# First self-attention stage: the normalisation's reciprocal and product stand at other places between the rounds of maxima

## What was changed

`normalise` is split in two. In the body the reciprocal moves from behind the second round of maxima to behind the fourth, and the product from there to behind the fifth. The third round and the layer norm's second step follow the second round directly.

```diff
-            def normalise(n, p):
+            def reciprocals(n, p):
                 dve.wait_ge(s.pv_done, G * (n + 1))
                 dve.reciprocal(rec[:, :], O[p][:, T:2 * T]).then_inc(s.recip_done, 1)
+
+            def normalise(n, p):
                 dve.wait_ge(s.recip_done, n + 1)
                 dve.tensor_tensor(out=oT[p][:, :], in0=O[p][:, 0:T], in1=rec[:, :], op=ALU.mult
                                   ).then_inc(s.heads_normed, 1)
...
                 steps[0]()
                 if nx:
                     maxima(n + 1, 1)
+                    maxima(n + 1, 2)
+                steps[1]()
+                if nx:
+                    maxima(n + 1, 3)
+                if has(n, -1):
+                    reciprocals(n - 1, 1 - p)
+                if nx:
+                    maxima(n + 1, 4)
                 if has(n, -1):
                     normalise(n - 1, 1 - p)
                 if nx:
-                    maxima(n + 1, 2)
-                steps[1]()
-                if nx:
-                    for i in range(3, NR):
-                        maxima(n + 1, i)
+                    maxima(n + 1, 5)
                     spread(n + 1)
...
             def epilogue():
+                reciprocals(B - 1, 1)
                 normalise(B - 1, 1)
                 final(B - 1, 1)
```

## What the kernel has to compute

```python
q = _heads(x @ Wq + bq)
k = _heads(x @ Wk + bk)
v = _heads(x @ Wv + bv)
att = jnp.einsum('bhqd,bhkd->bhqk', q, k) * scale
causal = jnp.tril(jnp.ones((T, T), bool))
att = jnp.where(causal[None, None], att, -jnp.inf)
y = jnp.einsum('bhqk,bhkd->bhqd', jax.nn.softmax(att, axis=-1), v)
...
return y @ Wp + bp
```

## Where the time went without the edit

| | |
|---|---|
| time, median of 3 runs | 2684.54 us (2682.8 to 2686.41) |
| the profiled execution's own time | 2682.75 us |
| its span | 2680.7 us |
| busy: PE / DVE / ACT / POOL | 1979.7 / 1676.9 / 941.6 / 1005.6 us |
| the stage's reductions, DVE L306, x192 | 123.7 us, mean 686 ns |
| idle time of DVE ahead of them, ended by PE | 74.7 us |
| the stage's reciprocals, DVE L318, x16 | 1745 / 1747 / 1758 ns least, median, most |

### One profiled run, no edit

How to read it: one execution, slowest core, us unless ns; L and a number is a source line. 1 busy time by engine, 2 the same in 40 slices (tenths; PEclk the granted TensorE clock), 3 DMA queues, 4 the chain that set the end, 5 groups by cost and what they waited for, 6 DMA issues and landing times. The chain is left out here.

```text
span 2680.7 us, 52921 instructions
## 1 busy us (share of the span) xinstructions
PE 1979.7 (74%) x17188; PEld 1291.8 (48%) x17188; DVE 1676.9 (63%) x4320; ACT 941.6 (35%) x1961; POOL 1005.6 (38%) x1781
## 2 busy tenths in 40 slices
PE   3888867739998677777757889887676222699856
PEld 1555544436665344444446566676443111466632
DVE  2666657754445566566523799637676766588659
ACT  0343323322221344444433444440232333355421
POOL 3334321020000377777853344462210445344310
PEclk9999978859999799999979799998788555699959
DMA  4000000000000010001000000000000000000000
GB/s 125 2 0 0 1 1 1 0 0 1 0 0 28 1 26 19 18 18 26 19 18 2 11 0 0 1 0 31 1 0 0 0 0 0 1 1 0 1 4 28
DMA packets 23690, 25.94 MB, mean 10 GB/s; under 512 B 4704, under 2 KB 19488, under 8 KB 23456
## 3 DMA queue, kind: packets, MB, share of 16 engines
q1 hardware_dynamic: 23584, 24.58, 3.6%
HBM read 13.04 MB, written 2.10 MB: 6 GB/s over the span
## 5 line engine op out<-in xcount | busy, mean ns | idle before, releaser
L980 DVE TENSOR_REDUCE negmax<-bank 128x2 f32<-128x512 f32 x256 | 164.4, 685 | 98.2 <-PE bank L1207 97.9
L1916 POOL TENSOR_TENSOR E<-E,recips 128x512 f32<-128x512 f32 x128 | 134.0, 1047 | 236.9 <-DVE recips L1875 236.7
L1068 POOL TENSOR_TENSOR prob<-prob 128x256 f32<-128x256 f32 x256 | 180.2, 739 | 0.0
L378 POOL TENSOR_SCALAR_AFFINE_SELECT prob<-prob 128x256 f32<-128x256 f32 x256 | 99.8, 408 | 205.9 <-ACT prob L419 205.9
L1128 ACT ACTIVATE prob<-bank 128x512 f32<-128x512 f32 x256 | 132.2, 602 | 118.0 <-PE bank L1230 118.0
L306 DVE TENSOR_REDUCE negmax<-bank 128x2 f32<-128x512 f32 (+1 forms) x192 | 123.7, 686 | 74.7 <-PE bank L480 74.7
L2059 PE MATMUL bank<-KX,xT 128*128 128x512 f32 x256 | 146.7, 658 | 19.7 <-ACT KX L1970 15.6
L160 POOL TENSOR_SCALAR veps<-mv 128x2 f32<-128x2 f32 x160 | 35.6, 222 | 322.2 <-DVE mv L191 319.7
L419 ACT ACTIVATE prob<-bank 128x384 f32<-128x384 f32 x256 | 106.3, 496 | 140.6 <-PE bank L506 140.6
L1062 POOL TENSOR_SCALAR_AFFINE_SELECT prob<-prob 128x256 f32<-128x256 f32 x256 | 99.2, 416 | 126.0 <-ACT prob L1128 121.8
L162 POOL TENSOR_TENSOR rstd<-veps,minus_half 128x2 f32<-128x2 f32 x192 | 137.3, 715 | 16.0
(11 more groups left out here) (345 smaller groups left out, 5272.1 us busy)
## 6 DMA issues: line engine op xcount, KB each, us to landing
shared<-recips SPq DMA_DIRECT2D x64, 128.0 KB, 3.2
out_x<-X SPq DMA_DIRECT2D x16, 128.0 KB, 1.8
row_tile<-in_rows SPq DMA_DIRECT2D x1, 1792.0 KB, 13.7
weights_first<-in_L_w SPq DMA_DIRECT2D x3, 512.0 KB, 5.7
sums<-Oraw SPq DMA_DIRECT2D x64, 16.0 KB, 1.7
ctxT<-in_ctxT SPq DMA_DIRECT2D x2, 256.0 KB, 9.3
weights_first<-in_L_w SPq DMA_DIRECT2D x2, 256.0 KB, 4.7
weights_second<-in_L_w SPq DMA_DIRECT2D x2, 256.0 KB, 3.2
```

The costliest lines, as they stand in the source:

```text
L378: pool.affine_select(out=b[:, 0:3:2, :], in_=b[:, 0:3:2, :], compare_op=ALU.is_ge, fill=0.0, base=0, pattern=[[0, 2], [1, P]], channel_mul ...
L980: dve.tensor_reduce(negmax[:, qt, :].rearrange("p (g j) -> p g j", g=G)[:, g0:g0 + 2, 2 * jp + odd], two_groups(bank), AX_X, ALU.max, nega ...
L1068: pool.tensor_tensor(out=exps[:, 0:T], in0=exps[:, 0:T], in1=exps[:, T:2 * T], op=ALU.add).then_inc(s.summed, 1)
L1916: pool.tensor_tensor(out=by_head(E[u]), in0=by_head(E[u]), in1=recips[u][:, :].unsqueeze(2).to_broadcast([P, HU, TC]), op=ALU.mult).then_i ...
```

## On the chip

The edit hardly moved the run time (-0.29%).

| | before | changed |
|---|---|---|
| median of 22 runs each, taken side by side | 2682.71 us (2678.32 to 2691.12) | 2676.49 us (2667.73 to 2685.05) |
| the profiled execution's own time / its span | 2682.75 / 2680.7 us | 2680.8 / 2678.8 us |
| DVE L306, mean, and idle time ahead ended by PE | 686 ns, 74.7 us | 683 ns, 69.5 us |
| a batch in the middle of the stage | 19.64 us | 19.13 us |

The ratio of changed to before is 0.9971, with a 95% interval of 0.9962 to 0.9980: 7.8 us less, 5.4 to 10.2 by the interval. (The two medians in the table lie 6.2 us apart; the text goes by the ratio.) The two profiled executions differ by only 1.9 us; why is shown further down. First the batch that answers to the earlier trace rows, in VectorE's timeline of the changed kernel.

A forecast was written before the change was run, and what follows sets the result against it. Latency between TensorE and VectorE was taken to bound the batch: 1.22 us gained less 0.77 to 0.85 given back, about 0.4 us times 14 batches, is 5.6 us, giving 2679.0 us, range 2675.5 to 2683.0.

The forecast's parts named there:

- latency between TensorE and VectorE bounds the batch: First self-attention stage, batch about 19.6 us: a round's matmuls wait until VectorE has reduced the round before.
- the fourth round starts 1.22 us earlier: Without reciprocal and product ahead of round three, round four's reduction starts near 206.45 instead of 207.67: 1.22 us gained.
- the fifth round holds the batch's end: Transposes of the batch after next wait for round five, forecast 0.37 to 0.45 us earlier; exponentials and last scores follow.
- the size of a batch's gain: Per batch, 1.22 us gained less 0.77 to 0.85 given back: about 0.4 us, times 14 is 5.6 us.
- the given-back term: Between rounds four and five, the reciprocal makes their starts 2.88 to 2.96 us apart, not 2.11: 0.77 to 0.85 lost.
- the product costs nothing ahead of the sixth round: Ahead of round six, the product takes 0.42 us in a gap of 1.37 us and costs nothing.
- something else might hold the fourth round: Without the 1.22 us gain, the reciprocal delays round five about 0.8 us in 14 batches: 2696 us; slower 0.06.

## Review

### Why the prediction was right in its direction and too small

The main cause first. The kernel became faster because VectorE's step for the product left the chain of rounds, in which TensorE and VectorE wait for each other. Before, the third reduction started 2.12 us behind the reciprocal's start: 1.78 until the product, which waits for the reciprocal, and 0.34 for the product. A reduction directly behind the reciprocal starts after 1.66 to 1.67 us. The product's own row before:

```profile
205.24 0.42 DVE L320 TENSOR_TENSOR oT<-bank,rec 128x256 f32<-128x256 f32 x1
```

So 0.46 us left the chain, and the reduction behind the reciprocal was 0.05 us shorter on top: 0.51 us in each of 14 batches. This was shown by moving the product alone, with the reciprocal left ahead of the third round: batches of 19.13 us, as with the whole change (19.64 before), and side by side 0.9977 of the time before against 0.9979 with the whole change. From the stage's first reduction to its last it took 300.2 and 300.1 us in two profiles, against 300.1 with the whole change. Moving the reciprocal brought nothing that these runs can show.

Point by point:

- That latency between TensorE and VectorE bounds the batch, and not the work of an engine: right. The work is the same, the batch is 0.51 us shorter, and with the reciprocal cut to one column (the other 255 are then not divided by their sums) it fell to 18.44 us.
- That the fourth round starts 1.22 us earlier once reciprocal and product no longer stand ahead of the third: right, 1.22 measured.
- That the reciprocal, now between the fourth and the fifth round, gives 0.77 to 0.85 us of it back: just too much, 0.76 measured. The lower end took 1.67 us from the reciprocal's start to the next reduction, and 1.66 was measured; the upper end took the reciprocal's whole 1.75, but a VectorE instruction that waits for nothing starts some 0.08 us before the one ahead of it has ended in the records.
- That the fifth round holds the batch's end: right. It started 0.46 us earlier (forecast 0.37 to 0.45), and the next batch 0.51. In all five kernels of this case the next batch starts 9.74 to 9.81 us behind the fifth round when the clock does not fall.
- **The step that failed** is the size of a batch's gain, 1.22 us less the 0.77 to 0.85 given back, taken as "about 0.4 us times 14 is 5.6 us". A batch gained 0.51 us, and the stage 7.2, in which one batch at its end gained 0.59. Of the 0.1 us that was missing, half is the given-back term (the fifth round started 0.46 us earlier, and the middle of the forecast was 0.41). The other half is a term that the prediction put at nothing, the length of the fifth round's first reduction: 629 ns behind the reciprocal instead of 682, so that the transposes start 0.69 us after it and not 0.74. No row of before had a reduction directly behind a reciprocal.
- That the product costs nothing ahead of the sixth round: right, 1.05 us of idle time stayed behind it.
- That something else might hold the fourth round, and the kernel then takes 2696 us: this did not happen, as the 1.22 us shows. A slowdown was near by another way that the prediction didn't name. With reciprocal and product both ahead of the fifth round, TensorE waited 1.21 us for the transposes, its granted clock fell in 9 of 13 batches of the one profiled execution, and the kernel took 1.0037 of the time before.
- The forecast of 2679.0 us lies 2.5 us above the median of 2676.49, which is inside the range. Its change was 5.5 us against 7.8 by the ratio of 0.9971 (5.4 to 10.2 by its interval); the batches at full clock account for 7.2 of these. The rest is not assigned: one batch of the kernel before lost 1.4 us to a fall of the clock, which no batch did in two profiles of the changed kernel, but one profile doesn't show how often this happens. The level had a second error: the forecast was taken off 2684.54 us, a median of three runs, and in the 22 runs beside the changed kernel the kernel before took 2682.71. From there, 2679.0 is a gain of only 3.7 us.
- The prediction's picture, 1.22 us gained and about 0.8 given back, sums correctly but hides what does it. Put as what stands between one round and the next, it is simpler: the reciprocal is on the chain at both places, and the product only before.

### What to carry to other kernels

Where two engines hand a bank back and forth, list what stands between each round and the next, and compare each piece with the idle gap at that place. A gap hides a piece only up to its length: 1.37 us hid the product of 0.42, while about 0.9 us hid just part of a reciprocal of 1.75 at either place. Moving the long piece from one such gap to another changed nothing; moving the short one to a gap that holds it whole brought all of the gain that these runs can show. And look at how long TensorE then waits in one place: here a wait of 0.70 us cost only itself, while one of 1.21 us went with a fall of the clock in 9 of 13 batches. The length alone does not decide it: a wait of 1.16 us at another place, in the kernel before, went with a fall in only one batch of 13.

### What the runs showed of the hardware that was not expected

- The granted clock fell in stretches of a few microseconds within a batch. With the whole change TensorE's waits in a batch are 0.70 us ahead of the transposes and 0.51 ahead of other rounds, and none of the batches from the second to the fourteenth took longer for it in two profiles. Before, with a wait of 1.16 us ahead of the fourth round and 0.51 ahead of others, one of 13 fell, from 2.4 to 1.2 GHz, and took 1.4 us more. With both operations ahead of the fifth round (0.51 twice, then 1.21) nine of 13 fell, at 1.0 to 1.3 us each. The Trainium skill, "TensorE: Matmul & The Clock Gate", section "A second HAM failure mode: psum-queue depth-cycling", says that short idles of TensorE between groups of matmuls can make its clock go back and forth between the two levels; the trace with nine falls agrees, where they cost 10.4 us. With the product moved alone TensorE waits 0.64 us ahead of the fourth round, and those batches showed no fall in two profiles either. Why the fall comes in some batches and not in the next one, at the same waits, stays open, and so does why waits of 1.16 and 1.21 us differ so much.
- A VectorE instruction that waits for the one ahead of it starts later than one that does not: the product 1.78 us behind the reciprocal's start, a reduction 1.66. That this is the wait and not the kind of operation is borne out where the product follows the fifth round, with its reciprocal long done: there it starts 0.08 us before the reductions ahead of it have ended (206.53, against 205.39 + 1.22), and directly behind the reciprocal 0.03 us after its end. The Trainium skill, "VectorE: DVE Perf Modes", section "The DRAIN you can't avoid", found that in a chain of eight copies the semaphores cost nothing extra; here the wait costs 0.12 us, and the measurement decides for this kernel.
- The first reduction of 512 elements directly behind the reciprocal of 256 columns took 629 to 631 ns, elsewhere in this stage 680 or more, in the third round as in the fifth. Behind the reciprocal of one column it took 692. Why was not tried.
- The reciprocal takes 1748 ns for 256 columns and 158 for one; the product of the same 256 columns takes 424.
